# Query and key parts stored in DRAM as stack rows: two loads of 96 rows per head, three stores per projection job

### What is the reference?

```python
# layer 0
h = window_attention(ln(x))     # windows of 128 tokens
h = topk_cross_attn(ln(x), ctx) # 1601 context rows, softmax over the 16 largest scores
x = x + swiglu(ln(x))           # (gates and residuals left out here)
# layer 1
h = self_attn(ln(x))            # all 2048 keys
h = cross_attn(ln(x), ctx)      # 1601 keys, mask
x = x + mlp(ln(x))
# each attention
scores = einsum('bqhd,bkhd->bhqk', q, k) / sqrt(16)
o = einsum('bhqk,bkhd->bqhd', softmax(scores), v)
```

### What does the change do?

The two DRAM tensors become [channel, stack row, token], so that a head's 96 rows are contiguous. `project` writes every copy of every part, with three DMAs per job: for q part 0 to rows 0 to 2, part 1 to rows 3 and 4, part 2 to row 5; for k parts 0 to 2, parts 0 and 1, part 0. `load_stack` is one DMA for q and one for k. Semaphore counts follow. The order of the 96 rows within a stack changes alike in q and k.

```diff
+Q_ROWS = ((0, 3, 0), (3, 2, 1), (5, 1, 2))
+K_ROWS = ((0, 3, 0), (3, 2, 0), (5, 1, 0))
...
-        q_dram = nc.dram_tensor("q_parts", [3, C, TOK], BF16, kind="Internal").ap()
-        k_dram = nc.dram_tensor("k_parts", [3, C, TOK], BF16, kind="Internal").ap()
+        q_dram = nc.dram_tensor("q_rows", [C, STACK // D, TOK], BF16, kind="Internal").ap()
+        k_dram = nc.dram_tensor("k_rows", [C, STACK // D, TOK], BF16, kind="Internal").ap()
...
-                        wait(act, put[j % 2], 16 * ((j0 + j) // 2))
+                        wait(act, put[j % 2], 48 * ((j0 + j) // 2))
...
-                        sp.dma_start(dst[:, blk * P:(blk + 1) * P, c0:c0 + n].rearrange("t p n -> p t n"),
-                                     part_b[:, j % 2, :, 0:n]).then_inc(put[j % 2], 16)
+                        rows = dst[blk * P:(blk + 1) * P, :, c0:c0 + n]
+                        for at, times, part in Q_ROWS if dst is q_dram else K_ROWS:
+                            src = part_b[:, j % 2, part:part + (1 if dst is q_dram else times), 0:n]
+                            if dst is q_dram and times > 1:
+                                src = src.to_broadcast([P, times, n])
+                            sp.dma_start(rows[:, at:at + times, :], src).then_inc(put[j % 2], 16)
...
-            at = 0
-            for part, times in ((0, 3), (1, 2), (2, 1)):
-                sp.dma_start(q_stack[at:at + times * D, slot, 0:n],
-                             q_dram[part:part + 1, rows, queries].to_broadcast([times, D, n])).then_inc(loaded[slot], 16)
-                sp.dma_start(k_stack[at:at + times * D, slot, 0:nk], k_dram[0:times, rows, 0:nk]).then_inc(loaded[slot], 16)
-                at += times * D
+            sp.dma_start(q_stack[0:STACK, slot, 0:n], q_dram[rows, :, queries].rearrange("d s n -> (d s) n")).then_inc(loaded[slot], 16)
+            sp.dma_start(k_stack[0:STACK, slot, 0:nk], k_dram[rows, :, 0:nk].rearrange("d s n -> (d s) n")).then_inc(loaded[slot], 16)
...
-                        pe.wait_ge(loaded[e], (h - e) * 48 + 96)
+                        pe.wait_ge(loaded[e], (h - e) * 16 + 32)
```

More of the change, by code:

```diff
@@ L479, in _ @@
                         sp.wait_ge(split_ok, j0 + j + 1)
-                        sp.dma_start(dst[:, blk * P:(blk + 1) * P, c0:c0 + n].rearrange("t p n -> p t n"),
-                                     part_b[:, j % 2, :, 0:n]).then_inc(put[j % 2], 16)
+                        rows = dst[blk * P:(blk + 1) * P, :, c0:c0 + n]
[4 more added lines that the diff above has]
+                            sp.dma_start(rows[:, at:at + times, :], src).then_inc(put[j % 2], 16)
                     for s in range(2):
-                        sp.wait_ge(put[s], 16 * ((j0 + len(jobs)) // 2))
+                        sp.wait_ge(put[s], 48 * ((j0 + len(jobs)) // 2))
         def load_stack(sp, h, slot, nk, loaded, c=None):
@@ L780, in stage_a @@
                         if a == 0 and c == 0:
-                            pe.wait_ge(loaded[e], 48 * (h - e) + 96)
+                            pe.wait_ge(loaded[e], 16 * (h - e) + 32)
                             if mask and isinstance(h, int) and h == 0:
@@ L1234, in unit @@
                     def unit(h, c, m):
-                        pe.wait_ge(loaded, 96 * (m + 1))
+                        pe.wait_ge(loaded, 32 * (m + 1))
                         for i in range(QT):
```

### Where does the old version spend its time?

One profiled execution on the slowest core, in us unless ns is written; L12 is line 12 of the kernel. 1 busy time (PEld: TensorE's weight loads), 2 busy tenths in 40 slices (PEclk: granted clock), 3 DMA queues, 4 the chain that ended last, 5 costly groups with the idle time before them and its releaser, 6 DMA issues. The chain is left out here.

```text
span 4252.7 us, 69708 instructions
## 1 busy us (share of the span) xinstructions
PE 3414.5 (80%) x18661; PEld 1465.2 (34%) x18662; DVE 2954.4 (69%) x10569; ACT 2416.9 (57%) x3825; POOL 103.2 (2%) x179
## 2 busy tenths in 40 slices
PE   6433757778877887877597799999997699999989
PEld 5222523333333333333354232222223233333346
DVE  4312568988898878898324788888885688878841
ACT  1211247776677767777211477777774366666641
POOL 0000100000000000000100000000001000000011
PEclk8655768887798777898798799999998799999989
DMA  3211110000000000000001100000000100000000
GB/s 130 75 41 38 41 34 8 8 15 8 9 8 9 8 9 15 8 8 2 30 1 65 50 16 16 15 15 15 15 16 12 55 15 20 13 15 19 14 1 20
DMA packets 61143, 96.98 MB, mean 23 GB/s; under 512 B 12176, under 2 KB 46490, under 8 KB 60316
## 3 DMA queue, kind: packets, MB, share of 16 engines
q1 hardware_dynamic: 55675, 87.71, 6.3%
q10 hardware_dynamic: 5152, 5.71, 0.4%
HBM read 66.70 MB, written 25.89 MB: 22 GB/s over the span
## 5 line engine op out<-in xcount | busy, mean ns | idle before, releaser
L933 ACT ACTIVATE work<-ps 128x512 f32<-128x512 f32 (+1 forms) x2688 | 1524.0, 596 | 618.5 <-PE ps L812 298.1
L808 PE MATMUL ps<-q_stack,k_stack 100*128 100x512 bf16 (+1 forms) x2688 | 1031.6, 405 | 279.8 <-ACT work L933 250.8
L990 DVE TENSOR_REDUCE part_max<-ps 128x1 f32<-128x1024 f32 (+1 forms) x1024 | 1086.3, 1102 | 182.6 <-PE ps L792 173.6
L792 PE MATMUL ps<-k_stack,q_stack 97*128 97x512 bf16 (+1 forms) x3072 | 851.3, 384 | 147.0 <-DMA k_stack<-k_parts 68.3
L826 PE MATMUL ps<-work,v_head 128*32 128x512 f32 (+1 forms) x5376 | 871.1, 653 | 12.1 <-issue 12.1
L808 PEld LDWEIGHTS ps<-q_stack,k_stack 100*128 100x128 bf16 (+1 forms) x2688 | 242.6, 100 | 1139.2 <-ACT work L933 965.0
L1006 DVE MAX8 hT<-scratch 128x8 f32<-128x80 f32 (+1 forms) x2560 | 378.9, 228 | 178.6 <-ACT scratch L917 159.2
L792 PEld LDWEIGHTS ps<-k_stack,q_stack 97*128 97x128 bf16 x3072 | 277.4, 103 | 502.6 <-issue 121.5
L1006 DVE MAX8 hT<-hT 128x8 f32<-128x80 f32 (+1 forms) x2560 | 374.4, 227 | 33.1 <-ACT hT L917 33.1
L812 PE MATMUL ps<-neg_ident,scratch 128*128 128x128 bf16 (+1 forms) x3328 | 371.4, 241 | 0.0
L812 PEld LDWEIGHTS ps<-neg_ident,scratch 128*128 128x128 bf16 (+1 forms) x3328 | 296.6, 110 | 130.8 <-issue 55.2
(11 more groups left out here) (161 smaller groups left out, 2870.9 us busy)
## 6 DMA issues: line engine op xcount, KB each, us to landing
q_parts<-work SPq DMA_DIRECT2D x32, 384.0 KB, 2.5
q_stack<-q_parts SPq DMA_DIRECT2D x64, 192.0 KB
k_parts<-work SPq DMA_DIRECT2D x28, 384.0 KB, 2.5
q_stack<-max_T SPq DMA_DIRECT2D x576, 1.0 KB
q_stack<-q_parts SPq DMA_DIRECT2D x64, 128.0 KB
k_stack<-k_parts SPq DMA_DIRECT2D x32, 192.0 KB
k_stack<-k_parts SPq DMA_DIRECT2D x32, 150.1 KB
k_stack<-k_parts SPq DMA_DIRECT2D x32, 128.0 KB
```

The source lines that it names most:

```text
L792: last = nc.tensor.matmul(ps[:, bank + (k0 - lo) // 512, 0:w], q_stack[0:A_ROWS, e, q:q + P], k_stack[0:A_ROWS, e, k0:k0 + w], start=True, ...
L808: last = nc.tensor.matmul(out, k_stack[0:B_ROWS, e, u * P:u * P + w], q_stack[0:B_ROWS, e, c * QC:(c + 1) * QC], start=True, stop=True)
L933: act.activation(probs[0:w, slot_of(e, c, u), :], ps[0:w, bank_of(e, c, u), :], ACT.Exp).then_inc(p_ok, 1)
L990: nc.vector.reduce_max(part_max[:, c % 2, a:a + 1], s, axis=AX.X).then_inc(a_read, 1)
```

### How long did it take before?

| what | value |
|---|---|
| time, median of 3 runs | 4256.58 us (4247.13 to 4265.89) |
| span of the profiled execution | 4252.7 us |
| TensorE matmul busy | 3414.5 us (80%) |
| VectorE busy | 2954.4 us (69%) |
| ScalarE busy | 2416.9 us (57%) |
| moved by DMA | 96.98 MB |
| mean granted TensorE clock | 0.856 |

### What was predicted before the run?

DMA latency was taken to set the pace where the change acts. Loads save 139 us in the window attention and 26 us at three starts, 165 us; stores add 45 us; net 120 us less gives 4,137 us, range 4,095 to 4,190.

### What happened to the run time?

Change in run time: -3.6%.

The changed kernel takes 4095.15 us (median of 4 runs, 4092.31 to 4101.27) against 4251.85 us before in the same comparison: a ratio of 0.9642, 95% interval 0.9604 to 0.968, so 157 us less. The span of the profiled execution falls from 4252.7 to 4099.6 us, by 153 us. The forecast was 4137 us with a range of 4095 to 4190; the time lies just above the lower end of the range.

What follows compares the result with a forecast made beforehand.

Steps and rivals of the forecast that it cites:

- The window attention waits for its loads: Window attention: TensorE's wait for each head's loads is all on the path; 8.7 us less per head, 139 us over 16.
- The load was priced at 5.2 us: Load of a head's stacks: one issue of 0.84 us ahead of a 4.3 us landing, like a plain weight load.
- Three attention starts give 26 us: Other three attentions: each waits for loads once, at its start; faster loads save 26 us in all.
- The doubled stores cost 45 us, nothing of it hidden: Projection jobs: storing 768 KB instead of 384 KB adds 1.4 us to each of 32 of 64 stores, 45 us.
- Nothing else moves: Rest of the kernel: implied unchanged, as the net 120 us counted only the loads' gain and the stores' cost.
- The rival: Stack loads: 96 rows still crawl at 55 KB per us, 165 us never come, doubled stores leave 4,300 us; slower 0.04.

### Why was the prediction right in its direction and short in its size?

**The main cause: the loads of a head's stacks, on the critical path of the window attention, went from 13.9 to 4.8 us because each is now spread over all 16 DMA engines.** A head was loaded by six DMAs, four of them with an outermost size of 3 or 2 copies; now it is two with 96 rows outermost. With everything of the change kept, two DMAs per head among it, but the outermost size written as 3, a head's load took 13.5 us again and the window attention 315 us instead of 177. With 6 the load took 8.9 us. With the old layout and the old stores kept, but each load cut into pieces of 16 rows (twelve DMAs instead of six), it took 7.9 us. So neither fewer DMAs nor adjacent rows in DRAM are the cause.

The Trainium skill ("DMA: Bandwidth & Descriptors", section "Why a DMA increments its semaphore by 16 and not by 1") says that a DMA uses the largest number of engines up to 16 that divides the slowest size, other than 1, of both sides. By that rule 96 rows use 16, and sizes of 6 and 3 use 6 and 3. The traces agree: the mean share of the 16 engines over a head's load was 60.5% with 96, 27.2% with 6, 16.0% with 3, and 17.1% before, and the load's packets were mostly 16 or 17, 6, 3, and 2 or 3 at a time.

Point by point:

- *The window attention waits for its loads, all of it on the path, 8.7 us less for each of 16 heads, 139 us.* Right: 9.1 us less per head, and the stage went from 324.5 to 177.1 us, 147 us less, with TensorE busy for 117 us of it in both. The load was priced at 5.2 us and took 4.8; its first issue became shorter too, from 0.84 to 0.35 us.
- *Three attention starts give 26 us.* Right: 9.8, 10.8 and 8.9 us, 29.5 in all. TensorE's wait at these starts is misleading here: its total went only from 68.3 to 65.3 us. That wait begins when TensorE has done its last projection matmul, so it now also holds the longer stores at the end of the projection: at the top-16 attention it began 10.3 us ahead of the load's first issue before and 17.5 us ahead after. There the load itself, from first issue to first matmul, went from 14.2 us (547.36 to 561.6) to 4.4 us (417.55 to 421.93), and TensorE was busy for 88.7 us of the first head before and 88.8 after, so the clock has no part in the 9.8 us.
- *The doubled stores cost 45 us, nothing of it hidden.* This step missed, though the sum is near: 37.6 us, 9 to 10 in each of four projections. It took ScalarE to wait for 32 of the 64 stores, 45 us longer in all, with nothing hidden. ScalarE's waits for stores rose from 31.8 us in 33 waits to 98.7 us in 53 (q and k together), 66.9 us more, but in the same stages its waits for TensorE fell from 65.1 to 32.2 us. About half of the longer stores took the place of a wait that was there before. More waits than counted and half of them hidden nearly cancel, so that 45 came near 37.6 is luck in part. The waits for the stores of q, before and after (us, times):

```profile
  ACT work L451: 13.8, 16
```

```profile
  ACT work L453: 52.7, 31
```

  The next two views, first of the kernel before and then of the one after, list what ScalarE sat idle for ahead of its first read of a job's result (us, times):

```profile
  PE ps L432: 65.1, 47
```

```profile
  PE ps L434: 32.2, 16
```

- *Nothing else moves.* This was implied, and it missed in the top-16 attention. From its second head on it was 14 us shorter, with the loads already ahead of their use. The windows view of that stretch (from the second head's start to the last head's: us, busy us of PE, PEld, DVE, ACT and POOL, then PEclk, DMA share, GB/s) shows the same instructions at another granted clock: before, 0.81; after, 0.83; and the unchanged kernel in a second trace, 0.77.

```profile
682.40:1872.80 1190.40, 931.33 (x5825) 405.60 (x5825) 1020.92 (x6144) 864.43 (x1094) 5.53 (x13) 0.81 0.03 9
```

```profile
542.80:1719.40 1176.60, 912.81 (x5825) 399.79 (x5824) 1019.30 (x6135) 862.15 (x1093) 5.57 (x14) 0.83 0.03 9
```

```profile
677.20:1890.30 1213.10, 967.72 (x5825) 417.49 (x5824) 1019.21 (x6126) 864.14 (x1092) 5.54 (x14) 0.77 0.03 9
```

  Two traces of one kernel differ by 22.7 us in this stretch, more than the 13.8 us between before and after, so these 14 us are not put down to the change. Whether a shorter window attention ahead of it favours the clock there stays open: of seven traces the two with the shortest one (177 and 224 us) have the highest clock there, 0.83, and the five with 243 to 326 us have 0.77 to 0.81, but no run isolates it.

The sum: 147.4 and 29.5 us less in the attentions that wait for loads, 37.6 more in the projections and 13.7 less in the rest of the top-16 attention make 153.0 of the 153.1 us between the two profiled executions. Against the forecast of 120 us less, the loads gave 12 us more, the stores cost 7 us less, and the rest of the top-16 attention, at a higher clock, gave 14. All three errors point the same way, and with them the time stays in the forecast's range of 4095 to 4190 us by 0.15 us alone: that it does is luck.

The rival, that loads of 96 rows would still crawl and leave only the cost of the stores, did not come true; its price of the stores was about right. With the new layout and stores but six narrow loads, the window attention took 323 us and the projections 39 us more than before.

### What carries over to other kernels?

When a DMA of hundreds of KB lands at a fraction of the rate of its neighbours, look at the share of the 16 engines in that stretch and then at the outermost size of both of its access patterns: a leading size of 2 or 3 copies is what to remove, by another order of the sizes, another layout, or pieces of 16 rows. Mind that outer sizes with one common stride count as one: 3 and 2 ran as 6 here. A second load with the same narrow size did not bring further engines: two loads of size 3 together kept 3 at work. Writing each copy at the producer, so that the consumer reads one block, doubled the store traffic for 38 us and saved 177; cutting the loads into pieces of 16 rows with the old stores saved 101 us in the window attention alone and cost nothing at the producer, so it is worth pricing first.

### What did the runs show of the hardware?

- The issue of a load on the sync engine depended on its shape more than on its bytes: at the median 0.77 to 0.81 us for up to 384 KB with an outermost size of 3 or 6, 0.33 and 0.38 us for the same bytes with 96 rows, and 0.37 us for up to 64 KB with 16.
- How many DMA engines a load used followed its outermost size and not the number of loads in flight: two loads of 384 KB with 96, 6 and 3 had mostly 16 or 17, 6 and 3 packets at a time. One engine moved 18, 21 and 24 KB per us with them, so 16 engines for 3 made a head's load 2.8 times as fast (13.5 to 4.8 us, issue and latency in it) and not 5.3 times.
- The top-16 attention from the start of its second head to the start of its last took 1174 to 1213 us in seven traces with the same instructions, and its length followed the mean granted clock: 1174.1 at 0.83, 1190.4 at 0.81, 1206.5 at 0.79, 1213.1 at 0.77. A change worth less than some 20 us cannot be read from the totals of two single runs of this kernel; it can be read from its stage.
